# A graph layer in float32: the aggregation stage of a two-layer kernel is re-tiled and unrolled, part of its splitting goes to POOL, and part of the row statistics goes to the last stage

**Trace summary.** One profiled execution on the slowest core, in us unless ns is written; L12 is line 12 of the kernel. 1 busy time (PEld: TensorE's weight loads), 2 busy tenths in 40 slices (PEclk: granted clock), 3 DMA queues, 4 the chain that ended last, 5 costly groups with the idle time before them and its releaser, 6 DMA issues.

```text
span 774.2 us, 11805 instructions
## 1 busy us (share of the span) xinstructions
PE 693.7 (90%) x3752; PEld 586.4 (76%) x3752; DVE 572.9 (74%) x973; ACT 500.1 (65%) x563; POOL 134.6 (17%) x279
## 2 busy tenths in 40 slices
PE   2058989889899698999989999999999999999997
PEld 1046868768687586877878878988888989898986
DVE  6839789889698797998989856778565555555553
ACT  3898889977999788899985336555433333333332
POOL 5120200203002003020011146444100000000000
PEclk9999989999899999999999999999999999999999
DMA  8997889878988797889837022225213232323220
GB/s 361 389 372 292 337 319 379 338 311 320 368 339 347 298 381 285 345 339 380 312 148 294 2 67 69 73 93 191 96 55 118 88 129 76 121 83 118 87 82 18
DMA packets 37504, 170.72 MB, mean 221 GB/s; under 512 B 3495, under 2 KB 23112, under 8 KB 23112
## 3 DMA queue, kind: packets, MB, share of 16 engines
q1 hardware_dynamic: 33416, 111.33, 37.7%
q0 software_dynamic: 4032, 58.72, 19.8%
HBM read 163.74 MB, written 6.29 MB: 220 GB/s over the span
## 4 chain that ended last, share of the span: by engine, by line
PE 59%; issue 18%; ACT 13%; DVE 5%; POOL 3%; ACTq 1%; DVEq 1%; DMA 0%; POOLq 0%; SPq 0%
PE ps L346 19%; PE ps L348 17%; PE ps L347 17%; ACT row L665 4%; PE ps L1464 4%; ACT ahi L674 3%; ACT row L659 3%; ACT gf L682 2%; DVE aggT L1060 1%; PE ps L1426 1%; DVE mn L947 1%; POOL pw L535 1%; PE ps L1354 1%; ACT Ghi L685 1%; DVE cmp L898 1%
## 5 line engine op out<-in xcount | busy, mean ns | idle before, releaser
L346 PE MATMUL ps<-ahi,Ghi 128*128 128x512 f32 x512 | 207.8, 406 | 59.9 <-DVE aggT L1060 31.9
L347 PE MATMUL ps<-alo,Ghi 128*128 128x512 f32 x512 | 205.1, 401 | 0.0
L348 PE MATMUL ps<-ahi,Glo 128*128 128x512 f32 x512 | 204.9, 400 | 0.0
L970 DVE TENSOR_TENSOR alo<-raw,ahi 128x1024 fp32r<-128x1024 f32 x128 | 156.5, 1248 | 35.1 <-ACT ahi L674 27.3
L346 PEld LDWEIGHTS ps<-ahi,Ghi 128*128 128x128 f32 x512 | 100.0, 195 | 87.4 <-issue 66.7
L674 ACT ACTIVATE ahi<-raw 128x1024 fp32r<-128x1024 f32 x128 | 130.8, 1049 | 47.8 <-PE ps L348 47.7
L659 ACT ACTIVATE row<-row 128x4096 f32<-128x4096 f32 x32 | 115.6, 3613 | 10.5 <-DMA row<-in_adj_dram 9.5
L348 PEld LDWEIGHTS ps<-ahi,Glo 128*128 128x128 f32 x512 | 99.6, 195 | 21.7
L347 PEld LDWEIGHTS ps<-alo,Ghi 128*128 128x128 f32 x512 | 100.2, 196 | 20.7
L853 ACT ACTIVATE PTh<-ps 128x512 fp32r<-128x512 f32 x64 | 38.2, 599 | 97.2 <-PE ps L1464 97.2
L665 ACT ACTIVATE row<-row,nboff 128x4096 f32<-128x4096 f32 (+1 forms) x32 | 91.3, 2853 | 14.1 <-POOL nboff L551 14.1
(11 more groups left out here) (154 smaller groups left out, 1084.4 us busy)
## 6 DMA issues: line engine op xcount, KB each, us to landing
raw<-in_adjT_dram SPq DMA_DIRECT2D x64, 1024.0 KB, 8.9
row<-in_adj_dram POOLq DMA_DIRECT2D x28, 2048.0 KB, 9.8
adjr<-in_adj_dram SPq DMA_DIRECT2D x16, 1024.0 KB, 5.1
row<-in_adj_dram SPq DMA_DIRECT2D x4, 2048.0 KB, 15.9
xg<-in_x_dram SPq DMA_DIRECT2D x16, 256.0 KB, 6.5
xc<-in_x_dram SPq DMA_DIRECT2D x8, 512.0 KB, 3.8
out_dram<-x SPq DMA_DIRECT2D x4, 512.0 KB, 2.8
x_scratch<-x SPq DMA_DIRECT2D x4, 512.0 KB, 5.0
```

Source lines behind the costliest of these rows:

```text
L346: e.matmul(o, lh, rh, start=first, stop=False)
L347: e.matmul(o, lh, rl, start=False, stop=False)
L348: return e.matmul(o, ll, rh, start=False, stop=last)
L970: dve.tensor_tensor(alo[c % 2][:, t, :], raw[c % 4][:, t, :], ahi[c % 2][:, t, :].bitcast(F32), ALU.subtract).then_inc(split_lo, 1)
```

**Old kernel.**

- median of 3 runs: 772.2 us (768.93 to 777.21)
- profiled execution, span: 774.2 us, granted TensorE clock 0.979 of full
- TensorE matmuls busy: 693.7 us (90%)
- VectorE busy: 572.9 us (74%)
- ScalarE busy: 500.1 us (65%)
- POOL busy: 134.6 us (17%)
- DMA moved: 170.72 MB, mean 221 GB/s

**Task.**

```python
h = jnp.maximum(_layernorm(x), 0.0)
deg = adj.sum(axis=1)
dis = (deg + 1e-8) ** (-0.5)
x = x + ((dis[:, None] * adj * dis[None, :]) @ h) @ W.T + b      # adj is 4096 x 4096
h = jnp.maximum(_layernorm(x), 0.0)
mask = graph_id[:, None] == graph_id[None, :]
query, key, value = h @ Wq.T + bq, h @ Wk.T + bk, h @ Wv.T + bv
a = jnp.where(mask, query @ key.T * scale, 0.0)
scores = (a + adj + adj) * jnp.where(mask, 1.0, -1000000.0)
out = x + (softmax(scores, axis=-1) * mask) @ value
```

**Patch.** The aggregation is unrolled into 64 sweeps. A sweep takes one 128-row tile of A^T times 2048 columns and writes all eight PSUM banks; banks are added to `aggT` after the last tile of a group of two (the first two groups) or four tiles, and the first of these additions is a copy. The last four tiles are done in eight steps of 512 columns, as before. Blocks are split in halves of 128 x 1024 that go through rings of six; of every four halves POOL makes both parts of one, ScalarE and VectorE the parts of three. POOL also makes the normalised features row by row, and the degree enters with the copy to `Ghi` and `Glo`. All row loads are issued from the queue of SP; row tiles have three buffers in place of four. All rows are still summed in the aggregation, but for 15 of the 16 upper tiles the minimum and the exponential over the first 2048 columns are made in the last stage, from a second load of these columns. The last stage is unrolled too and takes its tiles in another order. The core of the diff:

```diff
-GRP = 4
+GRP = 2
...
-CW = 512
+CW = 2048
...
+QW = 512
+NQ = N // QW
...
+GS = (2, 2, 4, 4, 4, 4, 4, 4, 4)
+XR = 4
+XGROUPS = TILES // XR
+SWEEPS = 2 * TILES
+TAIL = SWEEPS - NQ
+HALVES = 2 * SWEEPS
+RING_A = 6
+RING_G = 8
+RAWS = 4
+ROWPOS = (0, 1, 3, 4, 7, 8, 9, 10, 12, 13) + tuple(2 * r - 5 for r in range(10, 24)) + (43, 45, 46, 48, 50, 51, 53, 54)
...
+EARLY = 15
...
+def plan_sweeps():
+    sweeps, r0 = [], 0
+    for gi, n in enumerate(GS[:-1]):
+        for sc in range(2):
+            for b in range(n):
+                sweeps.append((r0 + b, sc, 2 * gi + sc, b == 0, b == n - 1))
+        r0 += n
+    return sweeps
+
+
...
+def on_pool(u):
+    return u % 2 == 1 and u // 2 % 2 == 1
...
+        raw = [sb(f"raw{i}", [P, CW], F32) for i in range(RAWS)]
+        ahi = [sb(f"ahi{i}", [P, 2 * QW], F32R) for i in range(RING_A)]
+        alo = [sb(f"alo{i}", [P, 2 * QW], F32R) for i in range(RING_A)]
...
-        row = [sb(f"row{i}", [P, N], F32) for i in range(4)]
+        row = [sb(f"row{i}", [P, N], F32) for i in range(3)]
...
+            def load_off(p):
+
+                if p >= 3:
+                    sp.wait_ge(offexp_done, p - 2)
+                sp.dma_start(offr[(p - 1) % 2][:, :], adj[upper_rows(p), 0:HALF]).then_inc(off_loaded[(p - 1) % 2], 16)
...
+            def features(r):
+
+                m, b = r // XR, r % XR
+                if r >= 2:
+                    pool.wait_ge(g_lo, r - 1)
+                pool.tensor_scalar(gf[r % 2][:, :], xg[m % 2][:, b, :], hs[m % 2][:, 0, b:b + 1],
+                                   hs[m % 2][:, 1, b:b + 1], ALU.mult, ALU.add).then_inc(gf_link, 1)
+                pool.wait_ge(gf_link, r + 1)
+                pool.tensor_scalar(gf[r % 2][:, :], gf[r % 2][:, :], 0.0, None, ALU.max).then_inc(gf_done, 1)
...
+            def split(u):
+
+                w, h = u // 2, u % 2
+                part = raw[w % RAWS][:, 2 * QW * h:2 * QW * h + 2 * QW]
+                pool.wait_ge(raw_loaded[w % RAWS], raw_count(w))
+                if u >= RING_A:
+                    pool.wait_ge(half_done, u - RING_A + 1)
+                pool.tensor_copy(ahi[u % RING_A][:, :], part).then_inc(hi_pool, 1)
+                pool.wait_ge(hi_pool, rank(u))
+                pool.tensor_tensor(alo[u % RING_A][:, :], part, ahi[u % RING_A][:, :].bitcast(F32), ALU.subtract)\
+                    .then_inc(lo_pool, 1)
...
+            for w in range(SWEEPS + 2):
+                if w == 0:
+                    rowsum(0)
+                    for k in range(4):
+                        act.wait_ge(gid_full, k + 1)
+                        act.activation(gidrow[:, QW * k:QW * k + QW], ps[4 + k][:, :], ACT.Copy)\
+                           .then_inc(gid_copied_act, 1)
+                if w < SWEEPS:
+                    split(2 * w)
+                if w == 0:
+                    scaled(0)
+                elif w in ROW_AT:
+                    rowsum(ROW_AT[w])
+                if w < SWEEPS and not on_pool(2 * w + 1):
+                    split(2 * w + 1)
+                if w > 2 and w - 1 in ROW_AT:
+                    scaled(ROW_AT[w - 1])
+                if w == 1:
+                    scaled(1)
+                if w in EXP_AT:
+                    exp_row(EXP_AT[w])
...
+                for p in range(HT):
                     for q in range(4):
-                        turned(i, q)
-                    if not isinstance(i, int) or i + 1 < HT:
-                        attend(i + 1, 1 - par)
-                        attend_shares(i + 1)
-
-                with act.Fori(0, HT // 2 - 1) as v:
-                    tile(v * 2, 0)
-                    tile(v * 2 + 1, 1)
-                tile(HT - 2, 0)
-                tile(HT - 1, 1)
+                        turned(p, q)
+                        if q == 1 and p + 1 < HT:
+                            off_row(p + 1)
+                    if p + 1 < HT:
+                        attend(p + 1)
+                        attend_shares(p + 1)
...
+            def off_least(p):
+
+                t = HT + UPPER[p]
+                dve.wait_ge(off_loaded[(p - 1) % 2], 16 * ((p - 1) // 2 + 1))
+                dve.tensor_reduce(mn[:, col(t)], offr[(p - 1) % 2][:, :], AX_X, ALU.min).then_inc(offmn_done, 1)
+                dve.wait_ge(offmn_done, p)
+                dve.tensor_scalar(nboff[:, col(t)], mn[:, col(t)], OFF, None, ALU.mult).then_inc(offnb_done, 1)
...
+            for w in range(SWEEPS + 2):
+                if w < 2:
+                    upper_sum(w)
+                if w == 0:
+                    graphs()
+                if w < SWEEPS:
+                    split(2 * w)
+                if w == 0:
+                    scaled(0)
+                if 2 <= w < TAIL + 2:
+                    gather(w - 2, range(4))
+                elif w >= TAIL + 2:
+                    gather_tail(w - 2 - TAIL)
+                if w < SWEEPS and not on_pool(2 * w + 1):
+                    split(2 * w + 1)
+                if 2 <= w < TAIL + 2:
+                    gather(w - 2, range(4, 8))
+                if w == 1:
+                    scaled(1)
+                elif w > 2 and w - 1 in ROW_AT:
+                    scaled(ROW_AT[w - 1])
+                if w == 2:
+                    fast_flag()
+                if w in MOMENTS:
+                    moments(MOMENTS[w])
+                if w in MINA_AT:
+                    least_first(MINA_AT[w])
+                if w in MINB_AT:
+                    least_second(MINB_AT[w])
+                if w == ROWPOS[EARLY] + 2:
+                    least_early(EARLY)
...
+            def sweep(v):
+
+                r, sc, qi, first, last_row = SWEEP[v]
+                if sc == 0:
+                    pe.wait_ge(g_lo, r + 1)
+                for h in range(2):
+                    u = 2 * v + h
+                    wait_lo(pe, u)
+                    for cl in range(2):
                         for k in range(KD):
-                            if h == 0:
-                                pe.wait_ge(acc_done, s * 2 + k + 1)
-                            for t in (2 * h, 2 * h + 1):
-                                last = mm3(pe, ps[UB + (2 * c + k) % UB][:, :],
-                                           Ghi[par][:, t, P * k:P * k + P], Glo[par][:, t, P * k:P * k + P],
-                                           ahi[c % 2][:, t, :], alo[c % 2][:, t, :], t == 0, t == GRP - 1)
-                            if h or k:
-                                last.then_inc(units, 1)
-                    if isinstance(g, int) and g == GROUPS - 1:
-                        if c == 3:
-                            fold()
-                        if c == 5:
-                            residual(0)
+                            j = 4 * h + 2 * cl + k
+                            if first:
+                                bank_free(qi, j)
+                            cols = slice(QW * cl, QW * cl + QW)
+                            last = mm3(pe, ps[j][:, :], Ghi[:, r % RING_G, P * k:P * k + P],
+                                       Glo[:, r % RING_G, P * k:P * k + P], ahi[u % RING_A][:, cols],
+                                       alo[u % RING_A][:, cols], first, last_row)
+                            if last_row and j not in (3, 7):
+                                last.then_inc(unit_done, 1)
+                    last.then_inc(half_done, 1)
```

More of the change, by code:

```diff
@@ L105, in gnn_kernel @@
         flag = sb("flag", [1, 1], I32)
[L106 to L112, removed]
+        mhalf = sb("mhalf", [P, XR], F32)
+        epsdeg = sb("epsdeg", [P, XR], F32)
+        bnst = sb("bnst", [P, XR, 6], F32)
+        mv = sb("mv", [P, XR, 2], F32)
+        pw = sb("pw", [P, 4, XR], F32)
+        hs = [sb(f"hs{i}", [P, 2, XR], F32) for i in range(2)]
         mx4 = sb("mx4", [P, CT], F32)
@@ L288, in gnn_kernel @@
         outt_stored = [sem(f"outt_stored{i}") for i in range(2)]
+        off_loaded = [sem(f"off_loaded{i}") for i in range(2)]
+        offmn_done = sem("offmn_done")
+        offnb_done = sem("offnb_done")
+        offexp_done = sem("offexp_done")
+        g_iota = sem("g_iota")
+        g_cmp = sem("g_cmp")
+        g_gid = sem("g_gid")
+        g_gidcopied = sem("g_gidcopied")
+        g_row = [sem(f"g_row{i}") for i in range(2)]
+        g_masklink = sem("g_masklink")
+        g_mn = sem("g_mn")
+        g_nb = sem("g_nb")
+        g_nexp = sem("g_nexp")
         g_load = sem("g_load")
@@ L308, in tiles_of, with tile_of, col, row_of @@
         def tiles_of(a, t):
[L310 to L322, removed]
+            return a[bass.ds(t * P, CT * P), :].rearrange("(b p) d -> p b d", p=P)
+        def tile_of(r):
+            return r // 2 + HT * (r % 2)
+        def col(t):
+            return slice(t, t + 1)
+        def row_of(r):
+            return row[2 if r % 2 else r // 2 % 2]
+        def row_ready(e, r):
+            slot = 2 if r % 2 else r // 2 % 2
+            before = [q for q in range(2, r + 1) if (2 if q % 2 else q // 2 % 2) == slot]
```

(101 more changed lines are left out.)

946 lines of the change are left out of this document (484 added, 462 removed).

**Estimate beforehand.** The prediction took TensorE, VectorE and DMA as nearly level in the aggregation, with TensorE's 351 us of matmuls plus remaining waits setting its end. It summed 772 - 56 (aggregation) + 5 (last stage) = 721 us, range 704 to 746.

**Effect.** The kernel now needs 3.6% more time.

The changed kernel takes 800.5 us (799.99 to 803.74), the kernel before 773.1 us beside it: a ratio of 1.0359, 95% interval 1.0323 to 1.0396. The forecast was 721 us. The profiled execution spans 798.4 us with a mean granted clock of 0.953 (0.979 before).

What follows compares the result with a forecast made beforehand.

Steps and rivals of the forecast that it cites:

- An earlier start: Start of aggregation: one row instead of four must be ready, so the first matmul comes at about 22 us.
- POOL takes 40 us from VectorE (32 low halves of 1.25 us): Aggregation: 32 of 128 low halves go from VectorE to POOL, 32 x 1.25 = 40 us of VectorE work removed.
- The 33 us of minima: Aggregation: 15 upper-row minima of about 2.2 us each leave VectorE, 33 us.
- 351 us of matmuls and some 16 us of waits in the stage: Aggregation: 1,536 matmuls at 0.228 us, about 8 us of folded weights and residual, some 16 us of waits left.
- other 55 us, mostly waits: Old aggregation, 406 us: beyond 351 us of matmuls, mostly waits, 27.9 us before the first matmul and 31.9 us for VectorE.
- The crowded rows: Aggregation: VectorE 20.3 us beside TensorE 21.9 us per four steps, DMA 350 us; rows crowd the front, given no time.
- The end of the stage: End of aggregation: near 397 us instead of 453, 56 us saved.
- Moved minima and exponentials cost 5 us in the last stage: Last stage: 15 minima and 15 exponentials fit beside TensorE but lengthen the in-order chain through the transposed tiles, 5 us.
- The strongest way to the slower side: POOL's late splits hold TensorE, eating 30 us, and moved work stands exposed: about 785 us; slower by over 1% 0.03.

**Why the forecast was wrong.**

The changed kernel took 3.6% longer than the old one (ratio 1.0359) where the forecast had 721 us. The main cause that the runs show is the reuse of the row buffers where rows crowd; it accounts for about half of the loss. The load of an even row tile of A waits for the exponential of the row four before it; the exponential waits for the minimum, this for the sum, and the sum for the load. That was so in the old kernel too, with its four buffers for all rows. But the old one took one row every two steps, and its exponential of row 4 (63.6 to 67.4 us) stood five steps and 30 us ahead of the sum of row 8 (97.7 us). The changed kernel takes rows 4 to 9 in sweeps 7 to 13, with the exponential of row 4 one sweep ahead of the sum of row 8, and there the chain is longer than the sweeps that it has. Loads of A^T stand behind the waiting row load, so the splits run dry: nothing was loaded from 100 to 112 us, and TensorE started 13 matmuls from 120 to 140 us. Just before, VectorE was the last link of the chain, busy 11.9 of 12 us. One more even buffer, with everything else slightly worse off (smaller rings), took the kernel from 1.0359 to 1.0219 times the old one, and from 1.0356 to 1.0159 where two places in the schedule had also been moved. This is 1.4 to 2.0% of 774 us, 11 to 15 us of the 27 us that the change lost; a third pair of kernels, with VectorE's additions placed earlier in both, gave 1.5%. The other half, and most of the 80 us between forecast and measurement, no single run explains; what the traces say of it stands below. No run spread the rows of the front over more sweeps.

Point by point:

- **An earlier start: right.** The forecast put the first matmul at about 22 us instead of 46.9; it came at 18 us.
- **POOL takes 40 us from VectorE (32 low halves of 1.25 us): wrong by almost all of it.** With POOL's splits put back on ScalarE and VectorE the kernel took 798.7 us, no more than with them, and VectorE's busy time was 582.3 us, only 3.2 us above the changed kernel's 579.1. The 33 us of minima did leave, near enough: the minima took 75 us of VectorE's time in the stage where they had taken 107. The remaining 96 low halves took 1.42 us beside POOL and 1.23 us without it (18 us together), the 32 small low parts of the features 0.76 against 0.49 us (9 us), and three splits of the weights 2.85 against 1.42 us (4 us). The Trainium skill, "SBUF — State Buffer", section "Who interferes with whom", says that a VectorE instruction with two SBUF inputs contends with a GpSimd instruction that reads SBUF, and that one with at most one SBUF input does not, outside certain modes. The trace agrees: the addition with one input in PSUM kept 0.68 us and the minimum over 2048 columns 2.29 us, while the low half, with two inputs in SBUF, grew.
- **351 us of matmuls and some 16 us of waits in the stage: the step that failed.** The forecast gave the stage 375 us: 1,536 matmuls at 0.228 us, the pace of a stretch at full clock, 8 us of other work and 16 us of waits. From its first matmul to its last the stage took 455 us: TensorE was busy 379 us, 20 more than forecast, and idle 76 us, 60 more. The old stage had been read wrongly too: of its "other 55 us, mostly waits" only 32 were waits, because the 27.9 us before the first matmul lie ahead of the stage, and TensorE was busy 374 us in it. The mean granted clock was 0.96 in the old stage and 0.92 in the changed one, not the 1.00 of the stretch that gave the price.
- **The crowded rows: named, but not priced.** For the waits the forecast took the engines' sums (VectorE 20.3 us beside TensorE's 21.9 us for four sweeps) and the bytes (134 MB at 383 GB/s, 350 us), saw both fit over the whole, and wrote that "the rows crowd the front" without pricing it. The sums were nearly right in the middle: from 140 to 340 us the changed kernel did 34.8 sweeps for the old one's 31.9 steps. Where rows crowd they were no use. From 80 to 140 us it did 4.7 sweeps for the old kernel's 9.7, and went from 3.3 ahead to 1.7 behind; the old one took one row every two steps there, from a queue of its own, and the changed one six rows in seven sweeps. Two prices were missing: the chain that frees a row buffer, and the bytes of the crowded stretch. Rows 4 to 9 and seven blocks of A^T are 19.9 MB, an estimated 48 us at the 412 GB/s that the kernel with one more even buffer reached there, for 38 us of matmuls.
- **The end of the stage: wrong, and only partly explained.** At 340 us the changed kernel was 1.2 sweeps (some 7 us) ahead, at the end 19 us behind, so it lost some 27 us in the last 16 sweeps. A third buffer for the even rows helped little there (from 340 us on 7.9 us a sweep, 8.1 without it, 6.4 in the old kernel). The trace shows what stands there: rows 24 to 31 within twelve sweeps, and VectorE's three weight splits, which took 8.4 us between 431 and 439 us while POOL worked in SBUF, with TensorE waiting 7.6 us behind them. Without POOL's splits the rest ran at 7.4 us a sweep and the last matmul came at 468.5 us, so POOL has a part in it. The odd rows had one buffer throughout; with a third even buffer and two places of the schedule moved SP's queue waited 92 us for their sums, 45 us in the changed kernel. No run gave them a second buffer or moved the rows in that stretch, so the shares stay open.
- **Moved minima and exponentials cost 5 us in the last stage: right.** Behind the aggregation lay 326 us for 321, though 34 us of minima and 30 us of exponentials had been added there and TensorE stayed at 80.0 of 80 us.
- **The strongest way to the slower side** named POOL's splits as late and the moved work as exposed, about 785 us. The side came true, its mechanism did not: without POOL's splits the kernel was at most half a per cent faster, and the moved work cost the 5 us of the main forecast.

Two other explanations were tried and did not hold. With the row loads issued from ScalarE's queue, so that they could not stand before loads of A^T, the kernel took 809.5 us: waits moved from A^T (69.4 to 24.8 us) to the rows (8.1 to 34.5 us). Each issue also held ScalarE some 0.8 us, so this does not settle what a queue of another engine would give. With VectorE's additions placed before the next split it took 806.6 us. In the best kernel, with the third even buffer and two places of the schedule moved (787.3 us, ratio 1.0159), 12 of the 27 us remain; some 5 of them lie behind the aggregation.

**What to carry to other kernels.**

When work is moved and buffers shrink, price the chain that frees a buffer (load, each engine's turn in its program order, next load) against the distance in the schedule at its most crowded place, not against the mean, and do the same with the bytes. Sums of busy time and of bytes can both fit while the stage runs dry. A load that waits gained nothing here from another queue while its buffer came free too late; a further buffer gained 1.4 to 2.0%. Take the price of an engine's work from its busy time over the whole stage, not from its fastest stretch, and count a wait only inside the stage that it belongs to. Before giving part of an engine's work to POOL, count what the giver's remaining instructions lose while both read SBUF.

**What the runs showed of the hardware.**

POOL and VectorE held each other up, and the times fit a wait for whole instructions rather than a shared speed. VectorE in the changed kernel, then POOL, while the weights are split:

```profile
429.51 1.61 DVE L993 TENSOR_TENSOR alo<-raw,ahi 128x1024 fp32r<-128x1024 f32 x1
431.04 8.39 DVE L1104 SCALAR_TENSOR_TENSOR Wlo<-Wraw,Whi 128x512 fp32r<-128x512 f32 x3
439.36 0.68 DVE L1104 SCALAR_TENSOR_TENSOR Vwl<-Wraw,Vwh 128x512 fp32r<-128x512 f32 x1
```

```profile
430.12 3.25 POOL L692 TENSOR_TENSOR alo<-raw,ahi 128x1024 fp32r<-128x1024 f32 x1
433.34 2.80 POOL L722 TENSOR_TENSOR xc<-xc,b0row 128x1024 f32<-128x1024 f32 x1
436.10 2.79 POOL L727 TENSOR_TENSOR Alo<-aggT,Ahi 128x1024 fp32r<-128x1024 f32 x1
```

Three splits of 128 x 512 end only when POOL's three instructions have ended (438.9 us); the fourth, of the same size, then takes 0.68 us. POOL's last two take 2.8 us each, and 2.39 us in the mean in the old kernel. With the splits taken from POOL and put back on ScalarE and VectorE, one POOL instruction (2.54 us) fell beside the same three splits, and they took 4.10 us, one wait of 2.1 us longer than three times 0.68. Most of VectorE's low parts were not touched: their median stayed at 1.22 us beside a mean of 1.42, and single ones took up to 3.4 us.

A starved TensorE also got a lower clock. In the changed kernel it had stood nearly idle from 115 us, and the granted clock, still full (2.4 GHz) up to 120 us, was half of it (1.2 GHz) or little more in the next 5 us:

```profile
110.00:115.00 5.00, 5.00 (x22) 4.15 (x23) 2.28 (x2) 2.18 (x2) 0.00 (x0) 1.00 0.39 105
115.00:120.00 5.00, 0.66 (x3) 0.20 (x2) 0.00 (x0) 0.00 (x0) 0.00 (x0) 1.00 0.96 408
120.00:125.00 5.00, 0.00 (x0) 0.00 (x0) 1.23 (x1) 2.50 (x2) 0.00 (x0) 0.52 1.04 444
```

DMA moved 396 GB/s over 60 us (140 to 200 us) from one queue and 444 GB/s in a stretch of 5 us, more than the 383 GB/s that the forecast took as its measure.
